# Forming the edges' factor in the sorting stage of a two-layer graph network

**Profiler page.** The page is one execution under the profiler, slowest core; times in us unless marked ns, Lnnn a source line. Parts: engine busy times, 40 slices in busy tenths (PEclk is TensorE's granted clock), DMA queues, the critical chain, the costliest instruction groups (busy, mean ns, idle before and its releaser), DMA issues. The chain is left out here.

```text
span 1156.2 us, 22920 instructions
## 1 busy us (share of the span) xinstructions
PE 910.6 (79%) x5587; PEld 629.2 (54%) x5588; DVE 834.0 (72%) x2121; ACT 510.4 (44%) x1484; POOL 729.7 (63%) x768
## 2 busy tenths in 40 slices
PE   2326546289999995882899999999999999999973
PEld 2223222045555553782676777777777767777653
DVE  8451011067777877861799999999999999999977
ACT  2213121022322222652566666666666666666630
POOL 5777777577777771001677777677767777776710
PEclk9857667689999998886899999999999999999996
DMA  9401011178777773014555554555555555555402
GB/s 335 108 15 34 24 33 43 40 231 242 242 238 241 239 233 63 32 65 162 181 164 176 181 166 160 177 174 166 165 177 175 163 173 175 169 161 178 143 2 91
DMA packets 107467, 171.56 MB, mean 148 GB/s; under 512 B 36038, under 2 KB 79162, under 8 KB 107292
## 3 DMA queue, kind: packets, MB, share of 16 engines
q0 software_dynamic: 31584, 122.92, 33.9%
q1 hardware_dynamic: 72060, 46.71, 13.3%
q10 hardware_dynamic: 3776, 1.38, 0.6%
HBM read 151.61 MB, written 19.35 MB: 148 GB/s over the span
## 5 line engine op out<-in xcount | busy, mean ns | idle before, releaser
L1118 POOL DMA_INDIRECT ring<-tab_d,ed x166 | 160.6, 968 | 69.1 <-issue 31.6
L765 PE MATMUL ps<-ring,aw 128*128 128x512 f32 x332 | 184.4, 643 | 22.6 <-DVE aw L713 14.4
L682 POOL DMA_INDIRECT ring<-xt_d,ed x166 | 158.4, 954 | 58.3 <-issue 43.6
L1128 POOL TENSOR_TENSOR dot<-ring,ed 128x768 f32<-128x768 f32 x83 | 122.2, 1473 | 110.8 <-issue 90.0
L424 POOL DMA_INDIRECT slots_d<-stage,stage_pos x157 | 154.4, 983 | 57.9 <-issue 48.7
L1160 PE MATMUL ps<-oh,mm_sb 128*128 128x128 f32 x1328 | 184.1, 282 | 4.9 <-DVE acc L1301 4.9
L1160 PEld LDWEIGHTS ps<-oh,mm_sb 128*128 128x128 f32 x1328 | 161.0, 192 | 23.3 <-issue 17.7
L1222 ACT ACTIVATE ohs<-oh,ed 128x128 f32<-128x128 f32 x498 | 161.5, 388 | 0.0
L1253 ACT ACTIVATE S_sb<-ps 128x512 f32<-128x512 f32 x166 | 90.1, 595 | 115.2 <-PE ps L1209 115.2
L1162 PE MATMUL ps<-ohs,mm_sb 128*128 128x384 f32 x332 | 134.7, 488 | 0.0
L1276 DVE TENSOR_TENSOR ps<-S_sb,ps 128x1024 f32<-128x1024 f32 x83 | 102.0, 1229 | 17.9 <-ACT S_sb L1253 16.4
(11 more groups left out here) (215 smaller groups left out, 1765.9 us busy)
## 6 DMA issues: line engine op xcount, KB each, us to landing
ilb<-f_d SPq DMA_DIRECT2D x83, 128.0 KB
ed<-slots_d SPq DMA_DIRECT2D x166, 38.0 KB, 3.5
tab_d<-tabrow SPq DMA_DIRECT2D x5, 896.0 KB, 3.7
f_d<-ft SPq DMA_DIRECT2D x83, 38.0 KB
slots_d<-fill SPq DMA_DIRECT2D x7, 418.0 KB, 4.4
ring<-xt_d,ed POOLq DMA_INDIRECT x166, 4.0
hcat<-f_d SPq DMA_DIRECT2D x83, 32.0 KB
s0b<-f_d SPq DMA_DIRECT2D x83, 32.0 KB
```

Source lines behind the costliest of these rows:

```text
L682: gp.indirect_dma_start(xg[:, c, k, :], None, xt_d[:, :], bass.IndirectOffsetOnAxis(ap=ed[:, c, k, JD:JD + 1].bitcast(I32), axis=0))\
L765: pe.matmul(ps[:, 2 * u, :], aw[:, r, k, :], xg[:, c, k, 0:D], start=(alone or k == 0), stop=(alone or k == 1))
L1118: gp.indirect_dma_start(xj[:, r, k, :], None, tab_d[:, :], bass.IndirectOffsetOnAxis(ap=ed[:, c, k, JD:JD + 1].bitcast(I32), axis=0))\
L1128: gp.tensor_tensor(dot[:, u, :, :, :], xj[:, r, :, P:D].rearrange("p k (m n) -> p k m n", m=3), ed[:, c, :, IL + 2:IL + 5].unsqueeze(3).to ...
```

**Old kernel.**

- Time, median of 3 (lowest to highest): 1157.99 us (1157.07 to 1159.69)
- Span of the profiled execution: 1156.2 us
- TensorE (PE) busy: 910.6 us, 79%
- VectorE (DVE) busy: 834.0 us, 72%
- GpSimd (POOL) busy: 729.7 us, 63%
- ScalarE (ACT) busy: 510.4 us, 44%
- DMA: 171.56 MB, mean 148 GB/s

**Reference program.**

```python
# first layer
emb = features @ W + b
e = exp(leaky_relu((emb @ a_src)[src] + (emb @ a_dst)[dst]))
results = segment_sum(e[:, None] * emb[dst], src) / segment_sum(e, src)[:, None]
# second layer (MUL = 128, 32 edge attributes, HID = 32, edge_sh of 4)
ip1 = einsum('eum,eum->eu', p1[edge_dst], p1[edge_src]) / 3.0
s0 = concatenate([p0[edge_dst], p0[edge_dst], ip1], -1)
w = ssp(edge_attr @ W_f1) @ W_f2 * (ssp(s0 @ W_s1) @ W_s2)   # E x 512
w1, w2, w3, w4 = split(w, 4, -1)
out0 = w1 * x0e * sh0 + w4 * (einsum('eum,em->eu', x1e, sh1) / sqrt(3.0))
out1 = w2 * x0e * sh1 + w3 * x1e * sh0      # with the axes of x1e and sh1
out = segment_sum(merge(out0, out1), edge_dst)
```

**Patch.** In the sorting stage the 32 hidden features of an edge are no longer put in its slot row. TensorE multiplies them by W_f2 there, four columns of 128 edges at a time (a quad, one column for each group of 32 rows of the array); ScalarE and VectorE copy the 512 results per edge into the stage, the first half multiplied by edge_sh's first component. A slot row is 520 numbers (2080 bytes) instead of 38 (152 bytes). The table is no longer filled beforehand: the slots that no edge takes are computed, and nine more scatters write padding rows to them. The stage's loops on all engines are written out. The first sweep turns only the local node numbers. The second sweep loads the factor of a group (128 partitions x 2 x 512) by DMA, forms only the nodes' factor by matmuls, and multiplies the two into SBUF; ScalarE's copy of one factor and VectorE's scaling of the features are gone.

```diff
-ROW = EA + SH + 2
+SMALL = 8
+ROW = D + SMALL
+PADC = (P * NT - E - EPAD) // P
+QC = 4
+QUADS = NS // QC
...
+                def quad(b, q):
+                    cols = slice(b * NS + q * QC, b * NS + q * QC + QC)
+                    late = slice(b * NS + q * QC + 2, b * NS + q * QC + QC)
+
+                    after(v, scattered[q], b * (QC * 16))
+                    v.tensor_copy(stage[:, q, :, D + IL], loc_i[:, cols])
+                    v.tensor_copy(stage[:, q, :, D + JD].bitcast(I32), si[:, 1, cols])
+                    v.tensor_copy(stage[:, q, :, D + DIR:D + DIR + SH - 1], er[:, cols, EA + 1:EA + SH])
+                    v.tensor_copy(stage_pos[:, q, :], rowpos[:, cols])
+
+                    v.wait_ge(fq_ready, b * QUADS + q + 1)
+                    v.tensor_tensor(stage[:, q, 2:QC, 0:HALF], psQ[:, 2:QC, 0:HALF], er[:, late, EA:EA + 1].to_broadcast([EP, 2, HALF]), ALU.mult)
+                    v.tensor_copy(stage[:, q, 2:QC, HALF:D], psQ[:, 2:QC, HALF:D]).then_inc(staged_v, 1)
...
-                g.wait_ge(filled, 16 * -(-NT // FILL))
...
+                g.wait_ge(pads_ready, 1)
+                g.sem_inc(issue, 1)
+                for c in range(PADC):
+                    g.indirect_dma_start(slots_d[:, :], bass.IndirectOffsetOnAxis(ap=pad_pos[:, c:c + 1], axis=0),
+                                         pad_row[:, :], None).then_inc(padded, 16)
+
+                for b in range(NBATCH):
+                    for q in range(QUADS):
+                        g.wait_ge(staged_v, b * QUADS + q + 1)
+                        g.sem_inc(issue, 1)
+                        g.wait_ge(staged_a, b * QUADS + q + 1)
+                        g.sem_inc(issue, 1)
+                        for k in range(min(QC, EC - b * NS - q * QC)):
+                            g.indirect_dma_start(slots_d[:, :], bass.IndirectOffsetOnAxis(ap=stage_pos[:, q, k:k + 1], axis=0),
+                                                 stage[:, q, k, :], None).then_inc(scattered[q], 16)
...
+                def quad(b, q):
+                    c0 = b * NS + q * QC
+
+                    after(act, scattered[q], b * (QC * 16))
+                    act.wait_ge(fq_ready, b * QUADS + q + 1)
+                    for k in range(2):
+                        act.activation(stage[:, q, k, 0:HALF], psQ[:, k, 0:HALF], ACT.Copy, scale=er[:, c0 + k, EA:EA + 1])
+                    act.activation(stage[:, q, 0:2, HALF:D], psQ[:, 0:2, HALF:D], ACT.Copy).then_inc(staged_a, 1)
...
+                def quad(b, q):
+
+                    pe.wait_ge(hf_used, b + 1)
+                    after(pe, staged_v, b * QUADS + q)
+                    after(pe, staged_a, b * QUADS + q)
+                    for k in range(QC):
+                        rows = slice(HID * k, HID * k + HID)
+                        mm = pe.matmul(psQ[:, k, :], hfT[rows, b % 2, EP * q:EP * q + EP],
+                                       wf2[rows, :].rearrange("h (a b n) -> h b a n", a=2, b=2), start=True, stop=True)
+                    mm.then_inc(fq_ready, 1)
...
-                    pe.transpose(psFT, ed[:, c, :, :].rearrange("p k w -> p (k w)"), ident[:, :]).then_inc(ft_turned, 1)
+                    pe.transpose(psFT, ed[:, c, :, IL], ident[:, :]).then_inc(ft_turned, 1)
...
-                    sp.dma_start(hcat[2 * HID:P, c, :], turned[:, 0:EA, :]).then_inc(ed2[c], 16)
-                    sp.dma_start(s0b[2 * HID:P, c, :], turned[:, IL + 1, :].unsqueeze(1).to_broadcast([2, EA, P])).then_inc(ed2[c], 16)
...
+                    sp.dma_start(ef[:, c % R, :, :], sd2[:, bass.ds(g * 2, 2), 0:D]).then_inc(ef_in[c % R], 16)
...
-                        if q < 2:
-                            pe.matmul(psS[:, q, :], hcat[rows, c, :], w2[rows, :], start=True, stop=True)
-                        else:
-                            pe.matmul(psF[:, q - 2, 0:2 * P], hs0[rows, u, :], w2[rows, 0:2 * P], start=True, stop=True)
-                    for q in range(2, 4):
-                        rows = slice(HID * q, HID * q + HID)
-                        mm = pe.matmul(psF[:, q - 2, 2 * P:D], hcat[rows, c, :], w2[rows, 2 * P:D], start=True, stop=True)
+                        mm = pe.matmul(psS[:, q, :], hs[rows, u, :], ws2[rows, :], start=True, stop=True)
...
-                    for k in range(2):
-                        ins = act.activation(S_sb[:, k, :], psS[:, k, :], ACT.Copy)
-                    ins.then_inc(s_copied, 1)
...
-                    v.tensor_tensor(psF, S_sb[:, :, :], psF, ALU.mult).then_inc(w_done, 1)
+                    v.wait_ge(ef_in[c % R], turn_of(c, n) * 16)
+                    v.wait_ge(f_ready, g + 1)
+                    v.tensor_tensor(w[:, :, :].rearrange("p k (h n) -> p (k h) n", h=2), psS,
+                                    ef[:, c % R, :, :].rearrange("p k (h n) -> p (k h) n", h=2), ALU.mult).then_inc(w_done, 1)
```

More of the change, by code:

```diff
@@ L220, in build @@
         xw_ready = sem("xw_ready")
[L222 to L243, removed]
+        psQ = ps[:, 1:1 + QC, :]
+        psW = ps[:, 0:8:7, :]
+        first_embed = {3: 0, 4: 1, 5: 3, 6: 4, 7: 6, 8: 7, 9: 9}
+        second_embed = {4: 2, 6: 5, 8: 8}
+        NLOADS = 24
         loads = [0]
@@ L263, in _ @@
                 v.sem_inc(rowtot_ready, 1)
+                v.tensor_scalar(pad_k[:, :], iota[:, 0:PADC], float(P), pcol[:, 0:1], ALU.mult, ALU.add)
                 v.wait_ge(base_ready, 1)
@@ L303, in other_places @@
                     places(cols)
[L304 to L328, removed]
@@ L349, in attention, with weights_ready @@
                     link(v, v.tensor_tensor(tblk[:, :], cnt[:, 0:2 * MIX], gb10[:, :], ALU.add))
[L351 to L355, removed]
-                    for h in range(2):
[L357 to L377, removed]
+                def weights_ready():
+                    v.wait_ge(in_w, 16 * NLOADS)
+                    for h in range(2):
+                        v.tensor_tensor(ws1ab[:, h, :], ws1[:, 0, :], ws1[:, 1, :], ALU.add)
+                        v.tensor_scalar(ws1c[:, h, :], ws1[:, 2, :], 1.0 / 3.0, None, ALU.mult)
+                    for q in (1, 3):
+                        rows = slice(HID * q, HID * q + HID)
+                        v.tensor_scalar(ws2[rows, P:2 * P], ws2[rows, P:2 * P], 1.0 / 3.0 ** 0.5, None, ALU.mult)
                 def embed(q):
@@ L383, in embed @@
                     v.tensor_tensor(xrow[:, 0:D], ps[:, 0, :], b_bc[:, :], ALU.add)
-                    v.tensor_scalar(xrow[:, TC:TC + 1], score[:, 1, bass.ds(q, 1)], 1.0, None, ALU.mult).then_inc(xt_ready, 1)
-                batches(v, rows, attention, scores, embed)
+                    v.tensor_scalar(xrow[:, TC:TC + 1], score[:, 1, q:q + 1], 1.0, None, ALU.mult).then_inc(xt_ready, 1)
+                hidden_out(0)
+                first_places()
+                v.wait_ge(in_d, 16)
+                v.wait_ge(in_er[0], 16)
@@ new lines, in _ @@
+                v.wait_ge(tails, 1)
+                for b in range(NBATCH):
+                    for q in range(QUADS):
+                        quad(b, q)
+                        if b == 0 and q == QUADS - 1:
+                            other_places()
+                        if b == 1 and q == 0:
+                            v.wait_ge(in_a, 48)
+                        if b == 1:
+                            weighted(q)
+                        if b == 2 and q == 0:
+                            v.wait_ge(wabc_ready, 2)
+                            v.wait_ge(in_x, 32)
+                        if b == 2:
+                            scores(2 * q)
+                            scores(2 * q + 1)
+                        if b == 3 and q == 0:
+                            scores(NB - 2)
+                            scores(NB - 1)
+                            for h in range(2):
+                                link(v, v.tensor_scalar(score[:, h, :], score[:, h, :], score0[:, h:h + 1], None, ALU.add))
+                            v.sem_inc(score_ready, 1)
+                            v.memset(xrow[:, ONE:ONE + 1], 1.0)
+                        if q == 2 and b + 1 < NBATCH:
+                            if b == 1:
+                                v.wait_ge(in_er[1], 16)
+                            hidden_out(b + 1)
+                        if q == 2 and b in first_embed:
+                            embed(first_embed[b])
+                    if b in second_embed:
+                        embed(second_embed[b])
+                    if b == 1:
+                        for h in range(2):
+                            link(v, v.scalar_tensor_tensor(junk[:, :], b_bc[:, :], 1.0, a_bc[:, h, :], ALU.mult, ALU.mult,
+                                                           accum_out=score0[:, h:h + 1]))
+                        v.sem_inc(wa_ready, 1)
+                    if b == 4:
+                        group_blocks()
+                    if b == 5:
+                        weights_ready()
@@ L418, in _ @@
-                g.wait_ge(filled, 16 * -(-NT // FILL))
```

(85 more changed lines are left out.)

349 lines of the change are left out of this document (185 added, 164 removed).

**Forecast.** The prediction took scatters and the embedding chain to pace the sorting stage and VectorE the second sweep, at 5.95 us per group. Sum: 1158 - 56 + 12 + 15 = 1129 us, range 1095 to 1165.

**Effect.** Slower: a run takes 9.6% more time than it did.

The kernel after takes 1267.8 us (median of 4, 1266.71 to 1269.08) against 1157.53 us (median of 4) for the kernel before: a ratio of 1.0958, with a 95% interval of 1.0927 to 1.0989. The forecast was 1129 us.

A forecast was written before the change was run, and what follows sets the result against it.

The forecast's parts named there:

- forecast 56 us shorter: Second sweep: each group takes 5.95 us, 0.67 less, over 83 groups, with VectorE setting the pace.
- its other work stays, with operands in SBUF instead of PSUM: Second sweep: VectorE loses only the feature scaling, 0.29 us, and the wait for ScalarE's copy; 5.8 us busy per group.
- The saving on TensorE: Second sweep: factor matmuls fall from 2.4 to about 0.7 us per group, TensorE from 6.35 to about 4.7 us.
- forecast 27 us longer: Sorting stage: 12 us for nine more scatters plus 15 us for batches with factor matmuls, drains and embeddings.
- 21 to 25 us per batch: Sorting stage: estimated time of each of seven batches with embeddings, against 20.6 us for its scatters.
- 15 were put down: Sorting stage: us added because factor matmuls and drains join the embeddings in one chain, in seven batches.
- the 12 us of the forecast: Sorting stage: cost of nine more scatters at 1.29 us each.
- That the wide scatters and the loads of the factor would fit: DMA: scatters of 266 KB at 206 GB/s bearable; second sweep's loads, about 265 GB/s in all, near full but fitting.
- The strongest way to slower: Sorting chain takes 30 us per batch (+70 us with padding), DMA-held second sweep gives back only 35: 1190 us; slower 0.17.

**Why the prediction was wrong.**

The forecast was 1129 us, faster by 29; measured were 1267.8 us against 1157.5, slower by 110. The range was 1095 to 1165, and the slow alternative 1190. Two steps failed, one for each stage, and a third, a term of the sum, was over-sized. The first sweep and the nodes, forecast unchanged, were 5.4 us shorter.

**The second sweep: forecast 56 us shorter, measured 38.7 us longer.** The failed step is "its other work stays, with operands in SBUF instead of PSUM": it took the durations of VectorE's instructions with them. This is the cause of the sweep's loss. The change writes the product of the two factors to SBUF, and three message instructions of each group then read two SBUF tiles while GpSimd works on SBUF. They took 1479, 996 and 945 ns instead of 948, 692 and 422, and VectorE, with fewer instructions than before, was busy 99.5 of 100 us: a group took 7.2 us instead of 6.8. With the product written to PSUM and nothing else altered the durations returned and the kernel took 1210.5 us. With GpSimd's tensor instructions left out and the product in SBUF it took 1210.3 us (one run), and the longest of the three 952 ns. With the product alone moved to SBUF in the kernel before, that kernel took 1228.7 us instead of 1156.3. Three runs from three sides: this cause is shown. In a group of the kernel after, each of the three starts while a GpSimd tensor instruction is running that lasts another 0.45 to 0.66 us, and takes 0.30 to 0.53 us longer than before. The Trainium skill, "SBUF — State Buffer", section "Who interferes with whom", states the rule: a VectorE instruction with two SBUF inputs contends with a GpSimd instruction that reads SBUF, over ports that they share under an exclusive lock. The trace agrees: 952 ns without GpSimd's tensor instructions, 1479 with them.

**The saving on TensorE was over-sized.** The forecast added the busy times of three groups of factor matmuls (16.9 + 10.5 + 9.0 us for 15 groups) to 2.4 us per group and let them fall to 0.7. They use different 32-row strips of the array and run at the same time. One group of the kernel before on TensorE's timeline:

```profile
803.41 0.70 PE L1204 MATMUL ps<-w,hcat 32*128 32x512 f32 x2
803.42 0.70 PE L1206 MATMUL ps<-w,hs 32*128 32x256 f32 x4
803.94 0.59 PE L1204 MATMUL ps<-w,hcat 32*128 32x512 f32 x2
803.96 0.60 PE L1209 MATMUL ps<-w,hcat 32*128 32x256 f32 x4
```

From 803.41 to 804.56 is 1.15 us, and the four that replace them take 0.71: 0.44 us saved, not 1.7. The Trainium skill, "TensorE: Matmul & The Clock Gate", section "Part 3: Packing small matmuls — row/col tiling", states that such matmuls run concurrently; the starts 0.01 us apart agree. The forecast also counted 15 groups in 100 us, where the starts are 6.8 us apart, so that TensorE's work per group was 6.5 us and not 6.35. With the change it had 6.1 us per group left, and not 4.7. VectorE's work had been forecast well: 5.8 us, against 5.95 with the contention taken away. But without the contention this sweep was only 17 us shorter than before (541.6 against 559.0 us), not 56, at 6.5 us per group: longer than either engine's own work. What held it was a cycle between the two. VectorE's products waited for TensorE's matmuls that fetch the sources, and TensorE's next group waited for the products. With those matmuls moved ahead of the second half of the sums, behind a new order on VectorE, the sweep fell to 502.4 us, 57 less than before. That this is the size of the forecast is luck: it was to come from the change alone, with VectorE as the limit, and it came with two new orders, with TensorE as the limit.

**The sorting stage: forecast 27 us longer, measured 76.9.** The mechanism was named, a chain of factor matmuls, drains and embeddings. Its size was wrong: 21 to 25 us per batch of 16 scatters were estimated, and from 200 to 300 us there were 54 scatters, 1.85 us each, 29.6 us per batch; over seven batches that is 63 us where 15 were put down. The estimate let the embedding overlap the drains. In the kernel it was one block: ScalarE's copy, a turning, a copy back and all its matmuls stood between the factor matmuls of one four columns and those of the next, which came 8.1 us apart where the four scatters need 5.1. TensorE, which waits in that chain, had a mean granted clock of 0.69 to 0.76 there, between its two levels of 1.2 and 2.4 GHz, and the same factor matmuls of four columns took 1.14 us at one place and 2.07 us 9 us later. With the embeddings cut in pieces behind the factor matmuls of each four columns the kernel took 1212.9 us, and the stage was 53 us shorter; TensorE's granted clock rose too, from 0.70 to 0.88 between 100 and 200 us, and how much of the 53 us that gave is not separated. With only ScalarE's copy taken out the kernel took 1249.5 us. Of the 76.9 us, 11.7 are the nine padding scatters, so the 12 us of the forecast were right, and 3.7 are the later start of the scatters, which the forecast did not have.

**The DMA.** That the wide scatters and the loads of the factor would fit was right: once the chain was cut and the attributes were prepared earlier, 80 scatters of 2080-byte rows went out between 100 and 200 us, 1.25 us each, and the second sweep ran at 260 GB/s and a DMA share of 0.86 in the best version.

**The strongest way to slower** had the stage right: 30 us per batch. Its own numbers give 77 us for that with the padding (7 batches of 9.4 us more, and nine scatters at 1.29 us), not the 70 written down, and 77 is what the stage lost. But it let the second sweep, held by DMA, still gain 35 us; DMA did not hold it, and it lost 39. Both losses are mended independently: product in PSUM 57 us, embeddings spread 55 us, both 111 us, which is the time of the kernel before (1156.6 against 1155.5 us). The equality is of the sums only: the sorting stage was still 25 us longer, the second sweep 17.5 us shorter and the part between 11 us shorter, for which no run gives a cause. With the cycle between VectorE and TensorE opened by a new order of their steps, and the attributes in the sorting stage prepared earlier, the kernel took 1110.7 us; the same orders gave the kernel before 1141.6 us.

**What to carry to other kernels.**

When a change moves a VectorE operand from PSUM to SBUF, look at what GpSimd does at that time: an instruction with two SBUF inputs took half as long again here, or twice as long, and the profile shows it as busy time, not as a wait. Do not add the busy times of groups of small matmuls on different strips of the array; take the start of the first to the end of the last from the timeline. A wait that moves to the next step when one step is moved can be the sign of a cycle between two engines, as it was here: find the step that each hands to the other, and move that one ahead of everything that does not need it.

**What the runs showed that was not expected.**

- The free halves of the four PSUM banks are enough for the product: the instruction that reads one half and writes the other took 1225 ns, as before (1229). This does not show that VectorE may use one half while TensorE writes the other. In no group did that happen: TensorE wrote the next group's factor only after VectorE had read the last of the product, and was done before VectorE wrote again.
- With both engines' new orders the DMA engines delivered 260 GB/s at a share of 0.86 and held nothing.
